# A wait for the landed rows ahead of every second batch of gathers, in the edge stage of a graph layer

**Profile.** The page is one execution under the profiler, slowest core; times in us unless marked ns, Lnnn a source line. Parts: engine busy times, 40 slices in busy tenths (PEclk is TensorE's granted clock), DMA queues, the critical chain, the costliest instruction groups (busy, mean ns, idle before and its releaser), DMA issues. The chain is left out here.

```text
span 2369.5 us, 33082 instructions
## 1 busy us (share of the span) xinstructions
PE 1769.3 (75%) x9918; PEld 1365.0 (58%) x9919; DVE 1180.2 (50%) x2737; ACT 800.1 (34%) x1613; POOL 1168.2 (49%) x1117
## 2 busy tenths in 40 slices
PE   4466666666655878576857798968479999999996
PEld 3344444434433545343534487857368888888885
DVE  7444444434442535353534566766944444444442
ACT  4122222222221223222322245844034444444443
POOL 2776666666666656666665300013034444444443
PEclk7777776767766878787877899976789999999998
DMA  7565555555553656565555445657712222222222
GB/s 264 186 210 166 185 187 183 185 166 187 186 194 123 214 171 204 175 213 174 195 176 192 143 166 179 226 171 226 279 33 47 46 48 47 45 45 45 45 47 35
DMA packets 141640, 355.83 MB, mean 150 GB/s; under 512 B 33066, under 2 KB 79305, under 8 KB 127227
## 3 DMA queue, kind: packets, MB, share of 16 engines
q0 software_dynamic: 66240, 156.59, 25.4%
q1 hardware_dynamic: 69068, 198.31, 23.7%
q10 hardware_dynamic: 6255, 0.10, 0.3%
HBM read 297.23 MB, written 57.68 MB: 150 GB/s over the span
## 5 line engine op out<-in xcount | busy, mean ns | idle before, releaser
L206 POOL DMA_INDIRECT gathered<-xn_rows,src_table x832 | 840.0, 1010 | 442.1 <-issue 245.1
L864 PE MATMUL bank<-edge_attr,dst_select 128*128 128x256 f32 x1664 | 472.4, 425 | 208.5 <-issue 165.9
L864 PEld LDWEIGHTS bank<-edge_attr,dst_select 128*128 128x128 f32 x1664 | 340.9, 211 | 322.0 <-issue 234.7
L1844 PE MATMUL bank<-rowsT_parts,expert_weights 128*128 128x256 f16 x3498 | 401.9, 274 | 9.9 <-issue 6.2
L1844 PEld LDWEIGHTS bank<-rowsT_parts,expert_weights 128*128 x3498 | 340.6, 98 | 57.6 <-issue 17.6
L1805 POOL DMA_INDIRECT out<-expert_out,output_row_of_slot x106 | 180.0, 1698 | 295.5 <-ACTq L1903 273.3
L679 DVE TENSOR_TENSOR edge_attr<-gathered,edge_attr 128x512 f32<-128x512 f32 x416 | 262.9, 693 | 23.4 <-DMA edge_attr<-in_edge_attr 10.2
L779 ACT ACTIVATE edge_attr<-edge_attr 128x2048 f32<-128x2048 f32 x104 | 198.7, 1910 | 211.3 <-DVE edge_attr L679 128.8
L1950 DVE SCALAR_TENSOR_TENSOR gated<-bank,silu 128x512 f32<-128x512 f32 x212 | 118.5, 559 | 181.3 <-ACT silu L1889 170.4
L1857 PE MATMUL bank<-expert_weights,gated_parts 128*128 x1802 | 205.5, 273 | 0.2 <-DVE gated_parts L1958 0.2
L1857 PEld LDWEIGHTS bank<-expert_weights,gated_parts 128*128 128x128 f16 x1802 | 176.0, 98 | 21.2 <-issue 0.7
(11 more groups left out here) (279 smaller groups left out, 2210.8 us busy)
## 6 DMA issues: line engine op xcount, KB each, us to landing
edge_attr<-in_edge_attr SPq DMA_DIRECT2D x104, 1024.0 KB
raw_weights<-in_L_ffn_w SPq DMA_DIRECT2D x32, 544.0 KB, 4.6
expert_weight_parts<-weight_parts SPq DMA_DIRECT2D x32, 544.0 KB, 3.1
expert_weights<-expert_weight_parts SPq DMA_DIRECT2D x8, 2176.0 KB, 24.7
gathered<-xn_rows,src_table POOLq DMA_INDIRECT x832
rows_in<-xn_rows SPq DMA_DIRECT2D x48, 128.0 KB
rows_in<-in_x SPq DMA_DIRECT2D x48, 128.0 KB
residual_rows<-key SPq DMA_DIRECT2D x48, 128.0 KB
```

The lines of the kernel that those rows point to most:

```text
L206: pool.indirect_dma_start(out=rows[:, e, :], out_offset=None, in_=k.xn_d[:, :], in_offset=bass.IndirectOffsetOnAxis(ap=k.src[:, b, e:e + 1 ...
L864: last = pe.matmul(WINP[j % 2][:, 0:C], SEL[j % 3][:, e, :], EA[j % 3][:, e, :], start=e == 0, stop=e == EK - 1)
L1844: last = pe.matmul(bank[:, jj * TT:(jj + 1) * TT], w(e, wp, at + b * step, 128), X16[h][:, xp, b, :], start=n == 0, stop=n == 3 * CB - 1)
```

**Starting point.**

| what | value |
|---|---|
| median of 3 timed runs | 2155.91 us (2155.13 to 2158.6) |
| the profiled execution, its span | 2369.5 us |
| busy PE / PEld | 1769.3 us (75%) / 1365.0 us (58%) |
| busy DVE / ACT / POOL | 1180.2 us (50%) / 800.1 us (34%) / 1168.2 us (49%) |
| gathers of the edge rows' sources (L206) | 832, busy 840.0 us, mean 1010 ns |
| DMA queue of the gathers and other indirect DMAs (q0) | 156.59 MB, 25.4% |
| DMA queue of SP's loads and stores (q1) | 198.31 MB, 23.7% |

**Reference program.**

```python
N, C, E = 6250, 256, 106250
xn = layernorm(x)                              # (N, C) float32
msg = relu(xn[src] + edge_attr)                # (E, C)
agg = zeros_like(xn).at[dst].add(msg)          # (N, C)
h = xn + agg
# h goes through the MLP (W1, batch norm, relu, W2) and the graph norms;
# mix(xn) = (v + q2 @ kv / sqrt(N)) @ W_out + b_out is computed beside the edges
x = x + gnn(h) + mix(xn)
x = x + moe(layernorm(x))                      # 8 experts, top 2
```

**Change tried.** At even batches b from 2 on, POOL waits, after the wait for the free buffer, until the semaphore of batch b-1 shows all eight of its gathers complete. At odd batches nothing changes. The program of the other engines is the same.

```diff
             for b in range(2, NB):
                 if b >= AHEAD:
                     pool.wait_ge(added, b - AHEAD + 1)
+                if b % 2 == 0:
+                    pool.wait_ge(g_in[(b - 1) % AHEAD], 16 * EK * ((b - 1) // AHEAD + 1))
                 gather(k, pool, b, GA[b % AHEAD], g_in[b % AHEAD])
```

**Predicted.** POOL's gathers were taken to bound the edge stage, near 1062 us timed. The 51 waits cost 138 us, less about 22 us of slack and 50 to 90 us allowed: +25 to +65 us, so 2195 us, range 2095 to 2250 us.

**Outcome.** The kernel now needs 6.7% more time.

The kernel with the change takes 2301.42 us (median of 4 runs, 2299.92 to 2304.27), the kernel before 2155.52 us (median of 4, 2153.21 to 2158.6). The ratio is 1.0671, with a 95% interval of 1.0656 to 1.0685: the change costs about 146 us.

What follows compares the result with a forecast made beforehand.

Steps and rivals of the forecast that it cites:

- POOL near its limit: Edge stage, timed run: estimated near 1062 us, close to the 1040 us POOL needs for 104 batches if it never waits.
- The price of one wait: POOL's 51 added waits: 2.7 us each, 138 us in all, if POOL bounds the edge stage.
- the slow first gather: POOL's first gather after a wait: 1.69 us rather than 0.95 us, counted in each wait's 2.7 us.
- the slack: Edge stage: waits hide where POOL would wait for an add anyway; about 22 us, plus 50 to 90 us allowed.
- the allowance: Edge stage: 50 to 90 us more off the cost, for slack hidden by the profile's spread and starvation that pauses relieve.
- The rival that 188.0 us of long waits would give way to short pauses: Edge stage: pauses every second batch replace POOL's long waits for adds, saving about 45 to 90 us; 2090 us; faster 0.35.

**Why the prediction was wrong.**

The forecast was 2195 us, 2095 to 2250 us, with slower the likelier side; 2301.42 us were measured. The direction held and the size did not: +40 us were forecast, +146 us came.

**The main cause of the measured time.** POOL (GpSimd) makes the descriptors of the gathers, and in timed runs it is the limit of the edge stage with no slack. In a profile of the unchanged kernel that is as long as its timed runs (span 2156.4 us), POOL issues 832 gathers in a row, DVE waits 451.9 us for gathered rows, and POOL never waits for an add. Each wait for the preceding batch leaves POOL idle from its last descriptors until the rows land, 50 times for 136.2 us. With 16.7 us of slower gathers, and less 10.1 us of short gaps between gathers that the stops replace, this delays the last gather by 142.8 us, and the time by as much. With the wait put four gathers later, so that they cover the landing, the kernel took 2162.06 us against 2160.78 us without any wait; the stops are the cost and not the order that the waits impose. With one gather in eight left out the kernel took 114 us less, 1.13 us for each of 101 gathers, so POOL's work on them is what the stage is short of.

**POOL near its limit.** The prediction put the timed stage near 1062 us of gathers, against 1040 us if POOL never waits. This was right in kind and near in size: the gathers ran from 53.1 to 1133.3 us, 1080 us.

**The price of one wait.** It was put at 2.7 us (2.0 us from the last gather's end to the landing, and 0.74 us for a slow first gather) and at 138 us in all. Measured were 2.72 us idle, and about 2.86 us in net cost (142.8 us over 50). The total was right, partly by luck. The landing was read well: over the 50 stops the rows were in 1.99 us after the last gather's end on average. The prediction left out that POOL's next gather starts only 0.74 us after that. Against this it took too much for the slow first gather (gathers are busy 16.7 us longer in all, 0.33 us a stop), and did not take off the short gaps between gathers that the stops replace (10.1 us in all). The Trainium skill, "DMA: Bandwidth & Descriptors", section "Anatomy of one DMA — SWDGE (gpsimd) path", gives a fixed cost of about 2.0 us for such a DMA, mostly the receipt of the write, plus the bytes at 436 GB/s. For 128 KB that makes an estimated 2.3 us; the trace shows 2.7 us at least and 3.3 us in the median from issue to landing, and the measured time decides.

**The step that failed: the slack.** "The slack above 1040 us is about 22 us, and I allow 50 to 90 us more for slack that the profile's spread over stages hides and for starvation that the pauses relieve." There was none of either: this term, 72 to 112 us taken off the cost, measured nothing, and without it the prediction's own 138 us would have given 2294 us. The distance from 1040 us to the real 1080 us is POOL's own work: 110 of the 832 gathers take 1.1 to 1.5 us, and the mean step is 1.30 us where the prediction took the usual 1.25 us. It was busy time booked as idle time. And pauses relieve nothing: with POOL kept off its gathers 51 times by fills of a scratch tile with drains, 5.7 us more each, the kernel took 2439.22 us, 278 us more, of 290 us that POOL was away.

**Where the allowance came from.** The profile of before showed POOL stopped for 188.0 us and DVE idle for long stretches. It was 214 us longer than the timed runs. The prediction noted that and worked out that the timed stage must be tight, but then still took back more than half of the cost (72 to 112 of 138 us) for effects that were seen only in that execution. The rival that 188.0 us of long waits would give way to short pauses, at 2090 us, rested on the rows of that profile alone, and had a chance of 0.35. It also spoke against the prediction's own estimate: a timed stage of 1062 us is 20.4 us for two batches, and 22.7 us for two batches with a pause would be slower and not faster. In the profile of timed length the stops did not exist.

**What to carry to other kernels.**

Where one engine issues gathers back to back and is the limit of its stage, look at every wait that it makes for its own last transfer. Here each exposed the landing, 2.72 us of idle time on average, and the stage grew by as much; the same wait after enough further issues to cover the landing (four, 5.0 us for a landing of 3.3 us) cost nothing. Before giving back part of a cost as slack, ask if the profile with the slack is as long as the timed runs; where it is 10% longer, as here, its idle time may not exist in the timed runs, and the better guide is the work of the engine that paces the stage, with the mean step and not the usual one. If a cost is taken per wait, check it at two counts: here twice the waits cost 2.8 times as much (402 us against 146 us), as the wait grew from 2.72 to 4.06 us. The long ones were those that began within 2.5 us after a 1 MB load of edge rows, which is a match in time and not a test.

**What the runs showed that was not expected.**

The same program had a profiled execution of 2369.5 us and another of 2156.4 us. In the long one PE's scatter matmuls had 165.9 us of "issue" gaps in 131 places, DVE was idle 282.9 us in 18 places until something remote ahead of one line alone, and POOL waited 188.0 us for adds; in the short one POOL waited for none. What slowed PE and DVE in the long one stays open. Two rows of the long one, from 60 to 1345 us (waited for, us in total, times, longest us):

```profile
PE bank L864 <- issue: 165.9, 131, 3.2
DVE key L699 <- remote: 282.9, 18, 27.2
```

The first gather after a stop takes 1.45 us on average where the usual one takes 0.95 us. But gathers of 1.1 to 1.5 us also come in an unbroken row of them (110 of 832 in the kernel before, 120 with the change), so that 50 stops added only 16.7 us to the busy time.

A fill followed by a drain right after a gather held POOL up: 2.12 us passed between the first and the second of six fills in one stop, and 110.5 us in all over 50 stops. That is near the 2 us that rows take to land after a gather's end. Whether the drain waited for the gathers was not tested.
